# Transformer block on 8 cores: a new order of the work inside a slot, and another PSUM bank for the third transposes

### What is the reference?

```python
x = x + layernorm(attn(layernorm(x)))   # 16 query heads, 4 KV heads of 64, q and k normalised,
                                        # RoPE, causal window of 512, softmax, projection
x = x + layernorm(relu(layernorm(x) @ w1 + b1) @ w2 + b2)   # width 4096
```

### Which lines change?

The eight FFN groups of a slot go to positions 0, 1, 3, 4, 5, 7, 8, 9 instead of 1, 2, 3, 4, 5, 6, 8, 9. The third transposes go from position 7 to position 6 and from the bank FB to DQ1, in which the second query half and the other two transposes also live (for the last two tiles to a part of SS). They therefore wait for the query's normalisation and for the copies of the second transposes, and the next second transposes wait for the copy of the third ones (`v_t3`). Reciprocals and division go ahead of the exponential and the mask of positions 1 and 6; the statistics of the third normalisation go to position 9 and its scale to position 1 of the next slot.

```diff
@@ -35,7 +35,7 @@
 
 
 POSITIONS = 10
-F_POS = (1, 2, 3, 4, 5, 6, 8, 9)
+F_POS = (0, 1, 3, 4, 5, 7, 8, 9)
 F_LAG = 6
 W2_SLOT = 10
 NF = NTILES * 8
@@ -176,7 +176,12 @@
         DQ1 = ps("DQ1", [128, 512])
         FB = ps("FB", [128, 512])
         t12 = DQ1[:, :].bitcast(BF16)
-        t3 = FB[:, :].bitcast(BF16)
+        t3_ss = SS[:, 0:512].bitcast(BF16)
+
+        def t3_bank(j):
+
+            return t12 if j + 2 < NTILES else t3_ss
+
 
         S = {s: ctx.enter_context(nc.semaphore(s)) for s in SEMS}
 
@@ -195,10 +200,6 @@
             if i < F_LAG or p not in F_POS:
                 return None
             return 8 * (i - F_LAG) + F_POS.index(p)
-
-        def groups_until(i, p):
-
-            return 8 * (i - F_LAG) + sum(q < p for q in F_POS) if i >= F_LAG else 0
 
 
         F_TWO = 8 * (NTILES - F_LAG)
@@ -377,6 +378,9 @@
             def t2(j, part):
                 if part == 0:
                     e.wait_ge(S["v_rope"], j + 1)
+
+                    if j >= 3:
+                        e.wait_ge(S["v_t3"], j - 2)
                     cols = (0, 1, 2, 3, 8, 9)
                 else:
                     e.wait_ge(S["v_t2"], 2 * j + 1)
@@ -432,19 +436,26 @@
                                    start=(c == 0), stop=(c == 7))
                 ins.then_inc(S["p_pj"], 1)
 
-            def t3_out(j, groups):
+            def t3_out(j):
                 e.wait_ge(S["g_ln3"], j + 1)
-                if groups > 0:
-                    e.wait_ge(S["a_f"], groups)
+                if j + 2 < NTILES:
+
+                    e.wait_ge(S["v_qkn"], 3 * min(j + 4, NTILES))
+                    e.wait_ge(S["v_t2"], 2 * min(j + 3, NTILES))
+                else:
+
+                    e.wait_ge(S["a_exp"], STEP0[NTILES])
+                    e.wait_ge(S["v_t3"], j)
+                t3 = t3_bank(j)
                 for c in range(8):
                     ins = e.transpose(t3[:, c * 128:(c + 1) * 128], ln3[:, c * 128:(c + 1) * 128], ident[:])
                 ins.then_inc(S["p_t3"], 1)
 
-            def ffn1(f, turned):
+            def ffn1(f):
                 sup, m = f // 32, f % 32
                 if f == 0:
                     e.wait_ge(S["d_w1"], 64)
-                e.wait_ge(S["v_t3"], turned)
+                e.wait_ge(S["v_t3"], 4 * (sup + 1))
                 if f == F_TWO + 1:
                     e.wait_ge(S["v_t2"], 2 * NTILES)
                 if f > 0:
@@ -465,16 +476,15 @@
                         kv(j)
                     if p in (2, 3):
                         q(j, p - 2)
-                if p == 7 and 2 <= i <= NTILES + 1:
-                    t3_out(i - 2, groups_until(i, p))
+                if p == 6 and 2 <= i <= NTILES + 1:
+                    t3_out(i - 2)
                 if p in (5, 6) and 1 <= i <= NTILES:
                     proj(i - 1, p - 5)
                 if p in (7, 9) and j < NTILES:
                     t2(j, (p - 7) // 2)
                 f = f_of(i, p)
                 if f is not None:
-
-                    ffn1(f, max(min(i - 1 if p >= 7 else i - 2, NTILES), 0))
+                    ffn1(f)
 
             e.wait_ge(S["d_c"], 48)
             e.wait_ge(S["d_wkv"], 16)
@@ -565,6 +575,8 @@
 
             def piece(i, p):
                 j = i + 1
+                if p == 1 and 2 <= i <= NTILES + 1:
+                    rstd_of(3, i - 2)
                 if j < NTILES:
                     if p in (1, 2, 3):
                         squares(j, p - 1)
@@ -577,8 +589,6 @@
                 f = f_of(i, p)
                 if f is not None:
                     relu(f)
-                if p == 9 and 1 <= i <= NTILES:
-                    rstd_of(3, i - 1)
 
             e.wait_ge(S["v_const"], 1)
             rstd_of(1, 0)
@@ -590,10 +600,10 @@
             for i in range(NTILES + F_LAG):
                 for p in range(POSITIONS):
                     s = step_at(i, p)
+                    if POSITIONS * i + p in ENDED_AT:
+                        recips(ENDED_AT[POSITIONS * i + p])
                     if s is not None:
                         exps(i, s)
-                    if POSITIONS * i + p in ENDED_AT:
-                        recips(ENDED_AT[POSITIONS * i + p])
                     piece(i, p)
             for j in range(NTILES):
                 rstd_of(4, j)
@@ -721,7 +731,7 @@
             def t3_out(j):
                 e.wait_ge(S["p_t3"], j + 1)
                 dst = heads(ln3T[(j // 4) % 2][:], 8)[:, :, (j % 4) * 128:(j % 4) * 128 + 128]
-                e.tensor_copy(dst, heads(t3[:, :], 8)).then_inc(S["v_t3"], 1)
+                e.tensor_copy(dst, heads(t3_bank(j)[:, :], 8)).then_inc(S["v_t3"], 1)
 
             def piece(i, p):
                 j = i + 1
@@ -737,15 +747,15 @@
                     normalise(j)
                 if p == 5 and j < NTILES:
                     rope(j)
+                if p == 6 and 2 <= i <= NTILES + 1:
+                    t3_out(i - 2)
                 if p in (5, 6) and 1 <= i <= NTILES:
                     pj_stats(i - 1, p - 5)
-                if p == 7 and 2 <= i <= NTILES + 1:
-                    t3_out(i - 2)
                 if p in (7, 9) and j < NTILES:
                     t2_out(j, (p - 7) // 2)
                 if p == 7 and 1 <= i <= NTILES:
                     pj_out(i - 1)
-                if p == 8 and 1 <= i <= NTILES:
+                if p == 9 and 1 <= i <= NTILES:
                     ln3_stats(i - 1)
 
             e.memset(VR[:], 1.0)
@@ -766,13 +776,13 @@
                 for p in range(POSITIONS):
                     s = step_at(i, p)
                     masked = s is not None and is_masked(i, s)
+                    if POSITIONS * i + p in ENDED_AT:
+                        y_out(ENDED_AT[POSITIONS * i + p])
                     if masked and p % 5 == 1:
                         mask(i, s)
                     piece(i, p)
                     if masked and p % 5 == 0:
                         mask(i, s)
-                    if POSITIONS * i + p in ENDED_AT:
-                        y_out(ENDED_AT[POSITIONS * i + p])
 
             e.wait_ge(S["d_b2"], 16)
             for j in range(NTILES):
```

### Where does the old version spend its time?

How to read it: one execution, slowest core, us unless ns; L and a number is a source line. 1 busy time by engine, 2 the same in 40 slices (tenths; PEclk the granted TensorE clock), 3 DMA queues, 4 the chain that set the end, 5 groups by cost and what they waited for, 6 DMA issues and landing times.

```text
span 1656.6 us, 23040 instructions; the slowest of 8 cores (1650.1 to 1656.6 us)
## 1 busy us (share of the span) xinstructions
PE 1500.2 (91%) x7328; PEld 642.8 (39%) x7328; DVE 814.2 (49%) x1522; ACT 683.2 (41%) x1145; POOL 128.7 (8%) x132
## 2 busy tenths in 40 slices
PE   2567789999999988999999999997999999999998
PEld 0222234444444433344444444333444444444443
DVE  2566666556666655556665566531023333333333
ACT  1334556666666644566666666652300000000000
POOL 2011101010110101110010101100000000000000
PEclk8678889999999999999999999999999999999999
DMA  9942112214343352212122121247165245424421
GB/s 186 173 101 77 39 51 90 90 64 111 106 127 103 93 125 76 103 65 77 64 88 91 64 77 64 82 160 267 64 223 177 98 156 179 177 97 158 176 78 47
DMA packets 36788, 184.06 MB, mean 111 GB/s; under 512 B 4112, under 2 KB 4128, under 8 KB 33216
## 3 DMA queue, kind: packets, MB, share of 16 engines
q1 hardware_dynamic: 32400, 117.98, 19.9%
q0 software_dynamic: 4272, 64.60, 15.6%
HBM read 138.00 MB, written 75.50 MB: 129 GB/s over the span
## 4 chain that ended last, share of the span: by engine, by line
PE 82%; ACT 5%; DVE 4%; issue 3%; DMA 3%; ACTq 2%; DVEq 1%; POOL 1%; POOLq 0%; SPq 0%
PE FB L454 24%; PE YS L511 13%; PE SS L511 13%; PE DQ L373 7%; PE YS L417 5%; PE DK L363 4%; PE DK L431 4%; PE SS L396 4%; PE DQ L431 3%; ACT sb_hst L563 3%; PE DQ L454 2%; ACT sb_E L546 2%; DMA sb_wq<-wq 2%; ACTq L521 1%; PE FB L440 1%
## 5 line engine op out<-in xcount | busy, mean ns | idle before, releaser
L454 PE MATMUL FB<-sb_ln3T,sb_w 128*128 128x512 bf16 x1856 | 441.6, 381 | 19.6 <-ACT sb_hst L563 17.1
L546 ACT ACTIVATE sb_E<-SS 128x1024 bf16<-128x1024 f32 x280 | 286.2, 1022 | 112.0 <-PE SS L396 102.0
L454 PEld LDWEIGHTS FB<-sb_ln3T,sb_w 128*128 128x128 bf16 x1856 | 175.6, 98 | 237.5 <-issue 39.8
L563 ACT ACTIVATE sb_hst<-FB,sb_b1f 128x512 bf16<-128x512 f32 x232 | 159.4, 687 | 258.7 <-PE FB L454 248.6
L520 ACT ACTIVATE sb_st<-sb_st,sb_epsc 128x1 f32<-128x1 f32 x128 | 37.0, 289 | 444.3 <-DVE sb_st L790 425.6
L417 PE MATMUL YS<-sb_E,sb_VR 128*128 128x512 bf16 x560 | 159.2, 385 | 5.3 <-DVE sb_yT L695 5.1
L373 PE MATMUL DQ<-sb_wq,sb_lnT 128*128 128x512 bf16 x512 | 124.9, 388 | 8.2 <-DMA sb_wq<-wq 8.2
L396 PE MATMUL SS<-sb_qT,sb_KT 64*128 64x512 bf16 x560 | 112.6, 398 | 19.0 <-ACT sb_E L546 19.0
L785 DVE TENSOR_TENSOR sb_w<-SS,sb_w 128x512 f32<-128x512 f32 x32 | 22.1, 691 | 203.2 <-PE SS L511 114.4
L643 DVE TENSOR_REDUCE sb_st<-sb_sq 128x8 f32<-128x512 bf16 (+1 forms) x96 | 57.0, 593 | 114.0 <-ACT sb_sq L533 114.0
L511 PE MATMUL SS<-sb_w,sb_hb 128*128 128x512 bf16 x512 | 111.8, 379 | 0.0
(11 more groups left out here) (78 smaller groups left out, 1465.4 us busy)
## 6 DMA issues: line engine op xcount, KB each, us to landing
hs<-sb_hst SPq DMA_DIRECT2D x64, 512.0 KB, 3.0
sb_xa<-x SPq DMA_DIRECT2D x32, 512.0 KB, 4.7
sb_xr<-x SPq DMA_DIRECT2D x32, 512.0 KB, 5.4
x1s<-sb_xr SPq DMA_DIRECT2D x32, 512.0 KB, 3.7
sb_hb<-hs POOLq DMA_DIRECT2D x4, 4096.0 KB, 17.4
sb_w<-hs POOLq DMA_DIRECT2D x4, 4096.0 KB, 17.0
sb_w<-x1s SPq DMA_DIRECT2D x32, 512.0 KB, 4.1
y<-sb_w SPq DMA_DIRECT2D x32, 512.0 KB, 2.9
```

Source lines behind the costliest of these rows:

```text
L454: ins = e.matmul(f_bank(f)[:, :], w1[:, off:off + 128], ln3T[sup % 2][:, c * 512:(c + 1) * 512], start=(c == 0), stop=(c == 7))
L546: e.activation(E[n % 4][:, :], SS[:, :], AF.Exp, scale=0.125).then_inc(S["a_exp"], 1)
L563: e.activation(hst[b % 2][:, (f % 4) * 512:(f % 4) * 512 + 512], f_bank(f)[:, :], AF.Relu, bias=b1f[:, m:m + 1]).then_inc(S["a_f"], 1)
```

### What were the times without the change?

| | |
|---|---|
| time, median of 3 runs | 1660.67 us (lowest 1660.37) |
| profiled execution: time / span of its slowest core | 1658.14 / 1656.6 us |
| PE, DVE, ACT busy over the span | 91%, 49%, 41% |
| PE busy in 300-500, 500-700, 700-900 us | 190.99, 179.63, 192.11 us of 200 each |
| granted clock there | 1.00, 0.98, 1.00 |
| exponential of one step (L546), mean | 1022 ns |
| mask of one step (L683), mean | 724 ns |
| a first-layer FFN matmul (L454), mean, 8 to a group | 381 ns |

### What did the forecast say?

PE was taken to bound the slots, so only its waits could move: plus 1.3 us in each of 22 slots, 29 us, less perhaps 10 in short slots and some 5 elsewhere, gave plus 14 us: 1675 us, range 1638 to 1700.

### Did it help?

New time over old: 1.0235, so slower.

The changed kernel takes 1699.53 us (median; 1660.52 us before): ratio 1.0235, 95% interval 1.0211 to 1.0258, so it is slower by 39.0 us. The loss lies wholly in the first stage: PE's first matmul of the second FFN layer starts at 1246.78 us in this trace and at 1206.58 us in that of before (the 1118 us given further up for it was too early: the last scores of the attention start at 1099.59 us there, while FFN groups still run).

What follows compares the result with a forecast made beforehand.

Steps and rivals of the forecast that it cites:

- new waits of 2.6 us: Positions 6 and 7: scores wait 1.1 us for the exponential, second transposes 1.5 us for the third ones' copy.
- removed waits of about 1.3 us: Per slot with five key blocks: waits of third transposes for the ReLU, scores for the exponential, and first transposes go.
- the sum: Whole kernel: 29 us lost in five-block slots, perhaps 10 kept in short slots, some 5 won elsewhere; plus 14 us.
- plus 1.3: Net loss in us for each of 22 slots with FFN groups and five key blocks, 29 us in all.
- a row of 4.4 us: The few long waits of the first transposes, to go since statistics no longer stand ahead of the copy.
- The 36 us of waits to be removed: At most: third transposes' ReLU wait 17.3 us, most of 14.7 us for the exponential, first transposes' long waits 4.4 us.
- some 15 us for short slots and better places: Perhaps 10 us kept in short slots at the second sequence's start, some 5 us from better-placed copies and statistics.

### Why was the prediction wrong?

The forecast was a small loss, 14 us (1675 us), from new waits of 2.6 us against removed waits of about 1.3 us in a slot (the stretch of work around the attention of one tile) with five key blocks. The measured loss is 39.0 us (1699.53 after 1660.52). The direction was right; the size was not. That 1699.53 lies just inside the stated range (1638 to 1700) is due to the width of the range: no term of the sum led there.

**The main cause, outright.** With the FFN group gone from position 6, the reciprocals placed ahead of the exponential and the division ahead of the mask make the exponential and the copy of the third transposes late. The second transposes, which now share a bank with the third ones, have to wait for that copy. So PE waits twice (0.78 and 1.71 us) within 2.9 us, and behind that TensorE runs at half its clock (granted clock 0.50) for some 3.4 us in 16 of 21 such slots. With the old order put back on ScalarE and VectorE and all else of the change kept, the kernel took 1631.73 us, so the order cost 67.8 us there. With four useless matmuls put into the gap ahead of the second transposes, which released nothing earlier, the changed kernel took 1670.52 us: some 29 of the 67.8 us go with the clock, and the other 38.8 us, by subtraction, with the order's delays themselves.

**What held.** The chain was worked out from the trace of before: reciprocals 1.9 us, exponential, division 1.39, mask 0.7, copy 0.69, and from it a wait of 1.1 us for the scores and 1.5 us for the second transposes. The trace after shows 0.78 and 1.71 us, 2.49 in place of 2.6. A slot without a fall of the clock takes 35.4 us after 34.2, plus 1.2, where plus 1.3 was forecast. With the clock kept up by the extra matmuls the whole kernel is 10.4 us slower than before (1670.52 - 1660.08, the kernel before as it was timed with this run); the sum said 14.

**The step that failed: PE's speed was held constant.** The sum priced a wait at its own length and every matmul at the duration that it had before. The trace after shows each fall to cost 1.7 us more: slots of 37.1 and of 35.4 us, with the same waits, differ only in it. 17 falls in all times 1.7 us make 28.9 us, and the run with the filled gap gives 29.0; one of the 17 lies in a short slot that was not filled, so 27 of these are shown to hang on the gap. The wait of 1.71 us thus cost about 3.4 us where the clock fell behind it. The trace of before had the warning: behind two waits of the first transposes, 2.06 and 1.86 us, in the short slots near 594 and 628 us the granted clock was 0.50 for a stretch, while the steady slots, with waits of 0.61 us apart from each other, stood at 1.00. The forecast used these same waits, in a row of 4.4 us, at their own length only. One of them, and windows of the kernel before around it (PE, PEld, DVE, ACT and POOL busy, then granted clock, DMA share, GB/s):

```profile
594.04 0.61 PE L355 MATMUL DQ<-sb_ident,sb_ln 128*128 128x128 bf16 x8 [2.06 <-DVE sb_qT L677]
...
594.00:596.00 2.00, 1.44 (x11) 0.70 (x12) 1.22 (x2) 0.66 (x1) 0.32 (x1) 0.66 1.00 260
596.00:598.00 2.00, 2.00 (x6) 0.73 (x5) 0.17 (x1) 0.36 (x1) 0.00 (x0) 0.50 0.97 363
```

The Trainium skill, in "TensorE: Matmul & The Clock Gate", section "HAM oscillation — how this bites in real kernels", tells of a kernel whose TensorE falls back to the slower clock in each wait of its loop, a wait of several microseconds for a transfer, and starts the next piece of work slow. This trace agrees in that the granted clock is 0.50 behind the waits. It differs in that two waits of 0.78 and 1.71 us are enough, and in that the fall comes in 16 of 21 slots and not in each.

**A smaller slip.** The 36 us of waits to be removed held those of the short slots as well. At 1.3 us in each of 22 slots, 28.6 us of them were spent on the slots with five key blocks and 7.8 us were left; the sum took off some 15 us for short slots and better places. By its own waits it should have said plus 21 us and not plus 14. The trace bears out the terms better than their derivation: from one set of first transposes to the next, the changed kernel gained 4.4 us by the start of slot 7 (248.87 us after 253.24) and 6.4 us in the four short slots at the start of the second sequence (128.8 after 135.2). It lost 50.6 us in 19 slots with five key blocks; 15 falls of the clock make 25.5 us of that, and what is left is the forecast 1.3 us in each slot.

**The gain that was in the change.** The new places of the FFN groups and the third transposes, which the forecast held worth some 36 us at most, are worth 28.4 us without the new order (1631.73 against 1660.08). But it is not the gain of 1.3 us in each slot with five key blocks that the forecast counted: a steady slot takes 33.9 us after 34.2, since 0.6 us of waiting for the division come in for two removed waits of 0.61 us and PE works some 0.2 us more, and most of the gain sits ahead of slot 7 (9.3 us) and in five slots at the start of the second sequence (13.1 us). The new order without the new places costs 9.5 us (1669.58). Both together should by these two give a gain of 18.9 us and give a loss of 39.0: 57.9 us are the work of the two meeting at position 6, where the order lengthens a chain on ScalarE and VectorE at the very place from which the other part took PE's cover. That part did two things there: it took the FFN group away, and by the shared bank it made the second transposes wait for the copy. No run separates the two.

### What carries over to other kernels?

When work is moved away from a place, ask which chain of another engine it covered there, and judge a change of order on that engine only together with the move: here the order alone cost 9.5 us, the move alone gained 28.4, and both together lost 39.0. When PE is close to full, price a new wait with the clock as well, from the stretches of the same trace in which a wait of that length was followed by a lower granted clock; PE's busy share doesn't show it, since slow matmuls count as busy. If a wait can't be removed, useful work pulled into it, or for a test even useless matmuls, tells what the clock costs.

### What did the runs show of the hardware?

Two waits of 0.78 and 1.71 us with only one pair of scores matmuls between them were enough for the granted clock to fall to 0.50; with 0.78 and 0.73 us, and four matmuls of 1.04 us in all between, it stayed at 1.00 in every one of these slots, on all 8 cores. The same waits at the same place did not always have the fall: 5 of 21 slots kept 1.00, four or five slots apart where no short slots lie between, with waits that differ by at most 0.06 us from those of 15 of the 16 others. Nor is it the slot that decides: on core 0 of the same execution the granted clock is 0.50 from 387 to 389 us, behind the same waits of 0.78 and 1.71 us, in slot 10, which kept 1.00 on the profiled core. What does decide stays open.
